# One packed word per column for GpSimd's waits, register loads of sixteen steps on TensorE, and twelve extra float32 products per sixteen steps

**Profile.** One profiled execution on the slowest core, in us unless ns is written; L12 is line 12 of the kernel. 1 busy time (PEld: TensorE's weight loads), 2 busy tenths in 40 slices (PEclk: granted clock), 3 DMA queues, 4 the chain that ended last, 5 costly groups with the idle time before them and its releaser, 6 DMA issues.

```text
span 17636.8 us, 311796 instructions
## 1 busy us (share of the span) xinstructions
PE 11710.7 (66%) x67022; PEld 7496.9 (43%) x67023; DVE 6527.3 (37%) x30913; ACT 3407.2 (19%) x9727; POOL 6212.5 (35%) x6084
## 2 busy tenths in 40 slices
PE   2444444444554554567767777676777899999999
PEld 2222222222444444435555555555556444444443
DVE  6666666665333333333333333333332100000000
ACT  1333333332000000002222222222222000000000
POOL 2000000001455455407888888888883000000000
PEclk6555555555555555578999999999996999999999
DMA  2222222222111111153333333333335798989898
GB/s 93 80 84 81 83 83 81 85 83 80 34 34 35 33 35 35 34 214 40 41 41 42 41 41 41 41 41 41 41 41 45 299 343 331 341 332 341 330 342 309
DMA packets 1177918, 2115.01 MB, mean 120 GB/s; under 512 B 404316, under 2 KB 1020527, under 8 KB 1076671
## 3 DMA queue, kind: packets, MB, share of 16 engines
q1 hardware_dynamic: 828198, 1822.92, 29.6%
q0 software_dynamic: 348960, 284.02, 12.1%
HBM read 1647.55 MB, written 458.86 MB: 119 GB/s over the span
## 4 chain that ended last, share of the span: by engine, by line
PE 39%; issue 26%; POOL 13%; POOLq 10%; DVE 6%; another core or an unknown queue 3%; DVEq 1%; ACT 1%; DMA 1%; SPq 0%; ACTq 0%
PE ps L1365 13%; POOLq L749 9%; POOL G L466 7%; PE ps L1370 7%; POOL reverse L781 5%; PE ps L1081 5%; PE ps L1120 3%; PE ps L1110 2%; PE ps L1100 1%; DVE hots L1685 1%; PE ps L1307 1%; DVE hots L1684 1%; DVE hots L1683 1%; POOL scatter_hold L780 1%
## 5 line engine op out<-in xcount | busy, mean ns | idle before, releaser
L1081 PE MATMUL ps<-hots 128*128 128x392 f16 x4859 | 1787.7, 479 | 2111.6 <-ACT stagebuf L810 823.5
L781 POOL DMA_INDIRECT reverse<-SD,sidx x1660 | 2654.1, 1599 | 389.2 <-issue 379.7
L1365 PE MATMUL ps<-chunk,feat 128*128 128x512 f16 (+1 forms) x10192 | 2278.9, 375 | 14.4 <-DVE feat L2000 13.5
L464 POOL TENSOR_TENSOR hold_out<-hold_in 128x1 f32<-128x1 f32 x166 | 78.2, 471 | 5529.2 <-DMA idx<-index_table 4465.8
L1081 PEld LDWEIGHTS ps<-hots 128*128 128x128 f16 x4859 | 681.3, 140 | 2986.1 <-issue 2927.8
L810 ACT ACTIVATE stagebuf<-ps 128x392 f32 x3248 | 1378.5, 521 | 2552.2 <-POOLq L762 2550.5
L466 POOL DMA_INDIRECT G<-h_table,idx x1660 | 1652.7, 996 | 493.1 <-issue 488.0
L466 POOL DMA_INDIRECT G<-kv_table,idx x1660 | 1596.1, 962 | 518.2 <-issue 518.2
L1683 DVE TENSOR_SCALAR hots<-count_lo,key_lo 128x128 f16<-128x128 f16 x4859 | 1203.8, 248 | 1298.2 <-PE ps L1084 1297.4
L1854 DVE TENSOR_TENSOR acc<-acc,ps 128x132 f32 x1660 | 485.4, 292 | 3123.9 <-PE ps L1231 3022.7
L1228 PE MATMUL ps<-MS,OH 128*128 128x128 f32 x3320 | 782.7, 319 | 1267.6 <-issue 938.8
(11 more groups left out here) (392 smaller groups left out, 17785.9 us busy)
## 6 DMA issues: line engine op xcount, KB each, us to landing
chunk<-adj SPq DMA_DIRECT2D x720, 1792.0 KB, 9.0
adj<-stagebuf SPq DMA_DIRECT2D x406, 784.0 KB, 5.2
chunk<-adj SPq DMA_DIRECT2D x60, 1232.0 KB, 7.5
G<-in_edge SPq DMA_DIRECT2D x1660, 32.0 KB
G<-kv_table,idx POOLq DMA_INDIRECT x1660
G<-h_table,idx POOLq DMA_INDIRECT x1660
reverse<-SD,sidx POOLq DMA_INDIRECT x1660
reverse<-acc SPq DMA_DIRECT2D x4, 3225.0 KB, 20.0
```

The lines of the kernel that those rows point to most:

```text
L781: nc.gpsimd.indirect_dma_start(reverse[j % R], bass.IndirectOffsetOnAxis(sidx[:, j:j + 1], 0), SD[:, j % R, :], None, compute_op=ALU.add). ...
L1081: nc.tensor.matmul(ps[:, bass.ds(held["to"][j % STEPW], 2 * COMBS)], hots[:, j % BRING, 0:P], hots[:, j % BRING, P:P + 2 * COMBS], start=F ...
L1365: nc.tensor.matmul(bank[k % 2][:, 0:cols], feat[0][:, hi, 0:2, :].rearrange("p a d -> p (a d)"), columns(chunk4, i % DRING, m, cols), star ...
```

**Timings so far.**

| what | value |
|---|---|
| time, median of 3 | 17633.94 us (17621.3 to 17635.7) |
| profiled execution, its own time | 17638.56 us |
| its span | 17636.8 us |
| PE busy over the span | 66% |
| DVE, ACT, POOL busy over the span | 37%, 19%, 35% |
| granted PE clock, mean | 0.768 of full speed |

**Reference program.**

```python
def step(feat, _):                     # four times, the last layer
    transformed = jnp.einsum('nd,khd->knh', feat, W) + b[:, None, :]
    msgs = transformed[etypes, src]
    a = jax.ops.segment_sum(msgs, dst, num_segments=num_nodes)
    feat = _gru_cell(a, feat, w_ih, w_hh, b_ih, b_hh)
    return (feat, None)
...
x = x + _L0_gnn_ref(h, edge_index, ...)      # attention
x = x + _L1_gnn_ref(h, ..., src, dst)        # convolution
x = x + _L2_gnn_ref(h, edge_attr_64, ..., src, dst)
x = x + _L3_gnn_ref(h, ..., src, dst, edge_type_4)
```

**Modification.** Three things change. The two words that POOL needs per column are packed into one: the row with the stores' counts is loaded once more, to another partition, DVE adds it times 8192 to the row with the steps, and `mark` loads 16 words per 16 columns and takes them apart with a shift and a mask. PE loads its registers once per 16 steps (`STEPW` from 8 to 16; the words are the same 36 in number). And PE gets float32 products of a 128x128 constant with a 128x120 constant, which go to the 120 columns of the open bank that nobody reads: four after step 7 and eight after step 15 of each body, where the register loads of the next body follow.

```diff
-STEPW, VIRTW, BATCH = 8, 16, 4
+STEPW, VIRTW, BATCH = 16, 16, 4
+ENDS = 8192
+WARM = 4
...
+        ringrow = cmps[:, :, :].rearrange("p a b -> p (a b)")[32:33, 0:2 * VPAD].bitcast(I32)
...
-            sp.wait_ge(tab_loaded, 16 * 9)
+            sp.wait_ge(cmp_used, 3 * CG + VC)
+            sp.dma_start(ringrow, virt_rows.rearrange("(q c) p -> q (c p)", q=3)[1:2, :]).then_inc(tab_loaded, 16)
+            sp.wait_ge(tab_loaded, 16 * 10)
...
-            pool.wait_ge(tab_loaded, 16 * 9)
+            pool.wait_ge(tab_loaded, 16 * 10)
+            pool.wait_ge(mark_made, 1)
...
             def mark(k, j, it):
                 if j == 0:
-                    held["end"], held["ring"] = words(32, k + 1, BSTEPS), words(64, k, NEV + EPRE)
-                pool.wait_ge(events_done, held["ring"][j] & 255)
-                pool.wait_ge(step_done, held["end"][j] & 8191)
+                    held["mark"] = words(32, k + 1, (NEV + EPRE + 1) * ENDS)
+                pool.wait_ge(events_done, held["mark"][j] >> 13 & 255)
+                pool.wait_ge(step_done, held["mark"][j] & (ENDS - 1))
                 pool.sem_inc(column_done, 1)
...
+            aside = ps[:, 2 * COMBS:8 * 512]
+
+            def busy(n, j):
+
+                for _ in range(n):
+                    nc.tensor.matmul(aside[:, bass.ds(held["clear"][j], 512 - 2 * COMBS)], ident[:, :], earlier[:, 0:512 - 2 * COMBS],
+                                     start=False, stop=True, skip_group_check=True)
...
                 nc.tensor.matmul(ps[:, bass.ds(held["clear"][j % STEPW], 1)], zero16[:, :], zero16[:, 0:1],
                                  start=True, stop=True, skip_group_check=True).then_inc(step_done, 1)
+                if j % 8 == 7:
+                    busy(WARM if j == 7 else 2 * WARM, j)
...
+            v.wait_ge(tab_loaded, 16 * 10)
+            both_(out=virttab[32:33, 1:VPAD], in0=ringrow[:, 0:VPAD - 1], scalar=float(ENDS), in1=virttab[32:33, 1:VPAD],
+                  op0=ALU.mult, op1=ALU.add).then_inc(mark_made, 1)
+            v.wait_ge(mark_made, 1)
```

More of the change, by code:

```diff
@@ L93 @@
 assert VPAD == 2 * SPAD
+assert BSTEPS < ENDS and (NEV + EPRE + 1) * ENDS <= 1 << 24
 assert STEPS % HS == 0 and STEPS % SLOTS and HS % GR == 0 and U == UP == SLOTS and U % HALF == 0 and UGR % 2 == 0
@@ L361, in build @@
         stored = [sem(f"stored{q}") for q in range(2)]
+        mark_made = sem("mark_made")
         built = sem("built")
@@ L798, in _ @@
                 nc.scalar.activation(key_hi[:, lo:lo + n * P], bank[2 + q % 2][:, 0:n * P], ACT.Copy).then_inc(key_copied, 1)
-            act.wait_ge(tab_loaded, 16 * 9)
+            act.wait_ge(tab_loaded, 16 * 10)
             held = {}
@@ L1057, in _ @@
                 last.then_inc(key_turned, 1)
-            pe.wait_ge(tab_loaded, 16 * 9)
+            pe.wait_ge(tab_loaded, 16 * 10)
             pe.wait_ge(key_copied, 10)
@@ L1669, in _ @@
                       op0=ALU.is_equal, op1=ALU.mult).then_inc(key_masked, 1)
+            v.wait_ge(tab_loaded, 16 * 10)
+            both_(out=virttab[32:33, 1:VPAD], in0=ringrow[:, 0:VPAD - 1], scalar=float(ENDS), in1=virttab[32:33, 1:VPAD],
+                  op0=ALU.mult, op1=ALU.add).then_inc(mark_made, 1)
+            v.wait_ge(mark_made, 1)
             v.wait_ge(key_copied, 10)
-            v.wait_ge(tab_stored, 48)
             link(nc.vector.memset(zero16[:, :], 0.0))
```

**Predicted.** POOL's register loads were taken to stand on the chain while PE ran out of free banks. Packing near 590 us, with the higher clock 870 to 1075 us in all, put at 850 us, gave 16780 us, range 16500 to 17200.

**Effect.** New time over old: 1.005, so close to no change.

The changed kernel takes 17712.72 us, the kernel before 17626.70 us in the same comparison: a ratio of 1.005, 95% interval 1.0039 to 1.006, 86 us slower. The profiled execution's span is 17706.6 us.

The account below looks back on a forecast made before the run.

Parts of the forecast that it names:

- the 850 us: Whole change: total saving forecast, below the 870 to 1075 us for 203 periods, as the clock is high only part-time.
- Loading 16 steps at once keeps the number of words and only moves them.: PE's register loads: the 36 words per 16 steps stay and only move; no saving or cost was given.
- Half of POOL's words go, which is about 4.3 us per period.: POOL's loads of 7.32 and 1.24 us: half the words go; about 2.9 us per 16-column period returns, near 590 us.
- 16.4 us per period: PE's work and stand-stills, 10.9 us per 16 steps, left under POOL's loads per 16 columns, where a period took 19.3 us.
- I expect the granted clock to rise for much of the stage.: PE in the stage: products close its gap, so the granted clock rises from 0.55.
- A step then takes PE about 0.2 us, and DVE's 0.535 us rules.: Stage at the higher clock: DVE sets the pace with some waiting, 14 to 15 us per period, 4.3 to 5.3 us saved.
- The eight after step 15 run while PE's sequencer loads registers, so little of them shows.: PE's products after step 15: about 0.2 us each, 0.4 us at the lower clock, mostly hidden behind register loads.
- The strongest way to the other side: Rival: clock stays low, products unhidden, 4.8 us per 16 steps on top of 10.9, 23.7 us per period; no chance given.

**Why the prediction was wrong.**

The forecast was 16780 us; the change measured 17712.72, 86 us slower than before. The main cause of the loss is the one part that was taken to be neutral. Loading TensorE's registers for 16 steps at once, in place of twice for 8, costs 300 us: with the packed words in both, and no products, 17659 us against 17358. This eats the 257 us that the packed words bring, and the products add about 50 us. -257 + 302 + 53 is +98 us; the change as a whole measured +86. The kernel before took 12 us less in the runs of the parts (17614.72 us) than in those of the whole (17626.70).

Against the forecast the three parts missed by like amounts. The packed words were to bring 590 us and brought 257, the longer loads were to cost nothing and cost 302, and the products with the higher clock were to bring the other 260 of the 850 us and cost 53.

- **"Loading 16 steps at once keeps the number of words and only moves them."** This step failed. The words are as many, and PE stands still for them as long: in the stretch from 2000 to 3000 us, its pauses with a register load in them come to 5.4 us per 16 steps with short loads and 5.5 us with long ones. But two pauses of 2.7 us on average have become one of 5.5. DVE makes a step's tile in 0.535 us, so a ring of eight buffers is full after 4.3 us at the latest, and then DVE stops as well. DVE waits for nothing but a free buffer there, so its work and its waits fill the time: 8.5 + 3.4 us per 16 steps with short loads, 8.5 + 4.5 with long ones. The 1.0 us more is some 307 us over the 4859 steps of the stage, where 302 were measured. That the ring is the cause is shown by a longer one: with 16 buffers and loads of 16 steps the kernel took 17293 us in place of 17659, and DVE waited 3.3 us per 16 steps, while the same ring with loads of 8 steps took 17359, as with eight buffers. The 366 us are more than the 302 that were lost; the granted clock in the same stretch was also higher, 0.64 in place of 0.58, and no run separates its share. How a stopped DVE comes back on PE is open in part. With the long loads and the short ring PE waited for tiles 34 times outside its pauses for loads, which it never did there with short loads or with the ring of 16, but for 22 us of 1000 only; its waits for evictions rose from 132 to 271 us and fell to 186 with the longer ring.

- **"Half of POOL's words go, which is about 4.3 us per period."** This step failed in size. The two loads of 7.32 and 1.24 us were taken for one piece that goes by its words, but the 7.1 us are the first load's own, and that one stays: median 7.03 us with 16 words per 16 columns, 203 times. Only the second load went, 1.24 us. The packed words alone took 257 us off the kernel (17357.61 us), which is 1.27 us in each of 203 periods; 590 us had been forecast for them. (By its own terms the forecast's 16.4 us per period should read 16.5, which is some 20 us of the 590.) The two durations stood side by side in the trace, in loads of the same 16 words, and had to be read as two kinds of load. The Trainium skill (DMA: Bandwidth & Descriptors, "Latency and other measured facts") gives a floor of about 600 ns for a `tensor_load`, the name that the trace has for these register loads. PE's loads in the kernel before agree with it, 592 ns at the least. POOL's first load takes about twelve times that, and the two durations for 16 words stay unexplained here.

- **"I expect the granted clock to rise for much of the stage."** This was right: 0.55 became 0.79 in the middle of the stage, between the two levels of 1.2 and 2.4 GHz. The Trainium skill (TensorE: Matmul & The Clock Gate, "Part 1: The HAM clock gate") says that the clock is held back until activity releases it, and the trace agrees, by those two numbers.

- **"A step then takes PE about 0.2 us, and DVE's 0.535 us rules."** The step time was right where the clock was high: the steps follow at 0.19 us in the trace. What it was worth was not forecast rightly. After a stand-still of 5.45 us the trace shows eight steps in a row at 0.35 us again, and these stand on the chain. From 2000 to 3000 us POOL's loads hold 28.0% of the chain, the steps 22.2%, time without a recorded wait 20.8%, the products 11.1%, and DVE's instructions 10.6%: DVE does not rule.

- **"The eight after step 15 run while PE's sequencer loads registers, so little of them shows."** Half right. Of 12 products per 16 steps, 1.27 us stand on the chain (10.4% of a stretch with 1314 steps), about 390 us in the whole stage. The kernel was only 53 us slower for them with long loads and 55 with short ones, so the higher clock, if nothing else, gave back some 330 us, a difference of these two numbers and no measurement of its own. By this estimate both are large and nearly cancel. Twelve more products cost 614 us: the clock, already at 0.81 with the first twelve, rose to 0.88 only, and there was little left to set against them.

- The strongest way to the other side, a clock that stays low and 18530 us, did not happen; the loss came by another way, which the forecast did not hold among its rivals.

**What to carry to other kernels.**

A group of work that is done "once for twice as many" may cost time if it makes an engine stand still for longer at a time, even where the stand-stills add up to the same: compare the longest pause with what the ring between this engine and its neighbour holds (buffers times the neighbour's time per buffer), and lengthen the ring along with the pause. Before a cost is put down as "per word" or "per byte", look at the instances one by one: two loads of the same size that take 7.1 and 1.24 us say that most of the cost is not in the size. And before a pause is put down to the engine that a view names, look whether the sequencer was loading registers in it. Extra products that raised TensorE's clock did not pay here; ask for the share of the chain that the steps hold, and set the products' own share against it.

**What was not expected of the hardware.**

A register load of 16 words on POOL takes 6.9 to 7.4 us as the first of a loop's body, and 1.24 us right behind another load; of 32 words, 10.57 us. ACT's load of 16 words, which is the first of its loop's body too, takes 1.02 us. PE's loads in the changed kernel have a median of 1.28 us, and the longest takes 3.96 us. What POOL's first load waits for is open: no run here changed what stands ahead of it.
